# Layer 0 attention of a two-layer transformer: another order of the first slots, and later weights loaded between the query transfers

### What does this kernel compute?

```python
mod = silu(c) @ ada_w + ada_b
sh_msa, sc_msa, g_msa, sh_mlp, sc_mlp, g_mlp = split(mod, 6)
h = layer_norm(x) * (1 + sc_msa) + sh_msa
q, k, v = h @ wq, h @ wk, h @ wv                     # (heads 16, tokens 512, 9)
att = softmax(q @ k.T / 3)                           # per head, 512 x 512
x = x + g_msa * ((att @ v) @ wo + wo_b)
h = layer_norm(x) * (1 + sc_mlp) + sh_mlp
x = x + g_mlp * (gelu(h @ fc1 + fc1_b) @ fc2 + fc2_b)
```

### What was edited?

- ScalarE writes the high parts of groups 1 to 3 (split_high), and GpSimd only the low parts (six operations of nine).
- Transposes of the pairs 2 and 3 come in slots 1 and 2 (before: 2 and 3), of the pairs 4 and 5 in slots 6 and 7, behind the exponential scores (before: 5 and 6, ahead of them), of 6 and 7 in slots 8 and 9 as before.
- VectorE copies the pairs 0 and 4 to 7 to kqT, ScalarE the pairs 1 to 3.
- The second gate product moves from slot 4 to slot 5; the constant matmuls of slots 1 to 10 are 8 (before: 13).
- The first half of a group's value products is cut in two, one part ahead of the exponential scores and one behind.
- Seven loads for later stages (layer 0's second and layer 1's modulation columns in three pieces, the first feed-forward weights, layer 1's query/key/value weights and their tails) are no longer issued ahead of the query transfers: one stands behind the transfer of each odd slot from 3 to 15.

```diff
--- before.py
+++ after.py
@@ -75,16 +75,18 @@
 NGRP = U * NHG
 NQM = 3
 NPROB = 3
-KQ_SLOT = {2: 2, 3: 3, 5: 4, 6: 5, 8: 6, 9: 7}
+KQ_SLOT = {1: 2, 2: 3, 6: 4, 7: 5, 8: 6, 9: 7}
+KQ_ACT = (1, 2, 3)
+KQ_DVE = (0, 4, 5, 6, 7)
 PV_SLOT = {11: (0, 0), 12: (0, 2), 15: (1, 0), 16: (1, 2), 19: (2, 0), 20: (2, 2), 23: (3, 0), 24: (3, 2), 29: (4, 0), 30: (4, 2)}
 OT_SLOT = {13: 0, 17: 1, 21: 2, 25: 3, 31: 4}
 OS_AFTER = {6: 0, 10: 1, 14: 2, 18: 3, 24: 4}
 HEADS_SLOT, PROJ_SLOT = 27, 28
 COPY_SLOT, RES_SLOT = 26, 27
 
-FILL_SLOT = {k: 2 if k in (4, 7, 10) else 1 for k in range(1, 11)}
-FILL_SLOT.update({26: 1, 27: 1})
+FILL_SLOT = {3: 1, 4: 1, 5: 2, 7: 1, 8: 1, 9: 1, 10: 1, 26: 1, 27: 1}
 COL_SLOT = 20
+LOAD_SLOT = 3
 
 
 PV1_STEP = {5: 0, 6: 1}
@@ -93,6 +95,8 @@
 NLOW1 = 6
 SPV1 = (1 + NSPLIT + NLOW1 + NSPLIT_K, 1 + NSPLIT + NLOW1 + NSPLIT_K + 3, 1 + NSPLIT + NLOW1 + NSPLIT_K)
 SPH1 = (0, 11, 13, 15)
+NHIGH = 3
+NLOW = NSPLIT - NHIGH
 NHV = (1, 2)
 
 
@@ -193,7 +197,7 @@
 
         LN = "st ag ve y z zr zt ztr h r".split()
         ln = [{n: sem(f"ln_{n}{k}") for n in LN} for k in range(4)]
-        ATT0 = "spv spp kq_tr kq_ev k0_ev m_mm m_max part st ex pv os_ev ot on".split()
+        ATT0 = "spv sph spp kq_tr kq_ev kv_ev m_mm m_max part st ex pv os_ev ot on".split()
         a0 = {n: sem(f"{n}0") for n in ATT0}
         qm_in = [[sem(f"qm_in{b}{j}") for j in range(TU)] for b in range(NQM)]
         ATT1 = "spv sph spp kq_tr kq_ev m_mm m_max part qm_tr qm_ev st ex pv os_ev os_v ot on".split()
@@ -245,6 +249,42 @@
             eng.tensor_tensor(qd[:, :, 5], qr, qd[:, :, 1], ALU.subtract).then_inc(sem_, 1)
             eng.wait_ge(sem_, at + 6)
             eng.tensor_tensor(kd[:, :, 4], kr, kd[:, :, 2], ALU.subtract).then_inc(sem_, 1)
+
+        def split_high(act, hg, tiles):
+            qs, qd, _ = split_views(hg, 0, tiles, sp_p)
+            ks, kd, _ = split_views(hg, 1, tiles, sp_p)
+            act.activation(qd[:, :, 0:5:2], spread(qs, 3), ACT.Copy).then_inc(a0["sph"], 1)
+            act.activation(kd[:, :, 0:2], spread(ks, 2), ACT.Copy).then_inc(a0["sph"], 1)
+            act.activation(kd[:, :, 5], ks, ACT.Copy).then_inc(a0["sph"], 1)
+
+        def low_begin(pool, n, hg, tiles):
+            qs, qd, qr = split_views(hg, 0, tiles, sp_p)
+            ks, kd, kr = split_views(hg, 1, tiles, sp_p)
+            pool.wait_ge(a0["sph"], NHIGH * n + 1)
+            pool.tensor_tensor(qr, qs, qd[:, :, 0], ALU.subtract).then_inc(a0["spp"], 1)
+            pool.wait_ge(a0["sph"], NHIGH * n + 2)
+            pool.tensor_tensor(kr, ks, kd[:, :, 0], ALU.subtract).then_inc(a0["spp"], 1)
+
+        def low_middle(pool, n, hg, tiles):
+            _, qd, qr = split_views(hg, 0, tiles, sp_p)
+            _, kd, kr = split_views(hg, 1, tiles, sp_p)
+            pool.wait_ge(a0["spp"], NLOW * n + 1)
+            pool.tensor_copy(qd[:, :, 1:4:2], spread(qr, 2)).then_inc(a0["spp"], 1)
+            pool.wait_ge(a0["spp"], NLOW * n + 2)
+            pool.tensor_copy(kd[:, :, 2:4], spread(kr, 2)).then_inc(a0["spp"], 1)
+
+        def low_end(pool, n, hg, tiles):
+            _, qd, qr = split_views(hg, 0, tiles, sp_p)
+            _, kd, kr = split_views(hg, 1, tiles, sp_p)
+            pool.wait_ge(a0["spp"], NLOW * n + 3)
+            pool.tensor_tensor(qd[:, :, 5], qr, qd[:, :, 1], ALU.subtract).then_inc(a0["spp"], 1)
+            pool.wait_ge(a0["spp"], NLOW * n + 4)
+            pool.tensor_tensor(kd[:, :, 4], kr, kd[:, :, 2], ALU.subtract).then_inc(a0["spp"], 1)
+
+        def kq_copied(n):
+            if n in KQ_ACT:
+                return a0["kq_ev"], KQ_ACT.index(n) + 1
+            return a0["kv_ev"], KQ_DVE.index(n) + 1
 
         def split_group(*args):
             split_begin(*args)
@@ -314,12 +354,18 @@
             sp.dma_start(wo_t[:, :, :], wo_tails).then_inc(s["wo_in"], 16)
             sp.dma_start(w2_0[:, 0:NM0 - 1, :], w2_a).then_inc(s["w2_in"], 16)
             sp.dma_start(w2_0[0:R0 + 1, NM0 - 1, :], w2_last).then_inc(s["w2_in"], 16)
-            sp.dma_start(ada_c1, ada_cols[:, NMOD:, :]).then_inc(s["ada1_in"], 16)
-            tails_in(W_FC1, W_GATE, 3, "wf_in")
-            sp.dma_start(w1_m[:, 0:HIDP], w1[:, 0:HIDP]).then_inc(s["w1_in"], 16)
-            tails_in(W_QKV[1], W_FC1, TU, "wt1_in")
-            sp.dma_start(wq_m[:, 1, :], wqkv[:, 1, :]).then_inc(s["wq1_in"], 16)
-
+
+            def later_load(i):
+                if i < 3:
+                    sp.dma_start(ada_c1[:, i * NMOD:(i + 1) * NMOD, :], ada_cols[:, (i + 1) * NMOD:(i + 2) * NMOD, :]).then_inc(s["ada1_in"], 16)
+                elif i == 3:
+                    sp.dma_start(w1_m[:, 0:HIDP], w1[:, 0:HIDP]).then_inc(s["w1_in"], 16)
+                elif i == 4:
+                    tails_in(W_FC1, W_GATE, 3, "wf_in")
+                elif i == 5:
+                    sp.dma_start(wq_m[:, 1, :], wqkv[:, 1, :]).then_inc(s["wq1_in"], 16)
+                elif i == 6:
+                    tails_in(W_QKV[1], W_FC1, TU, "wt1_in")
 
             for k in range(NSLOT):
                 u, n, j = slot_of(k)
@@ -330,7 +376,8 @@
                     sp.wait_ge(a0["st"], 4 * (g - NQM + 1))
                 sp.dma_start_transpose(qmT0[:, g % NQM, j * P:(j + 1) * P],
                                        qk[:, 0, hg, TU * u + j, 2 * pp:2 * pp + 2, :].rearrange("p h c -> p (h c)")).then_inc(qm_in[g % NQM][j], 16)
-
+                if k % 2 and k >= LOAD_SLOT:
+                    later_load((k - LOAD_SLOT) // 2)
 
             sp.dma_start(w2_1[:, :, :], w2_e).then_inc(s["w2e_in"], 16)
             sp.dma_start(b2_row[:, :, :].rearrange("p e d -> p (e d)"), b2.partition_broadcast(P)).then_inc(s["w2e_in"], 16)
@@ -433,26 +480,26 @@
             for u in range(U):
                 pool.wait_ge(s["qk_ev"], TU * (u + 1))
                 pool.wait_ge(a0["spv"], NSPLIT * (u + 1))
-                ts = norm_tiles(0, u)
-                split_group(pool, a0["spp"], NSPLIT * u, 1, ts, ts, sp_p)
-                pool.wait_ge(a0["spp"], NSPLIT * (u + 1))
-            g2, g3 = [(pool, a0["spp"], NSPLIT * hg, hg, range(T), range(T), sp_p) for hg in range(2, NHG)]
+                low = (pool, u, 1, norm_tiles(0, u))
+                low_begin(*low)
+                low_middle(*low)
+                low_end(*low)
+                pool.wait_ge(a0["spp"], NLOW * (u + 1))
+            g2, g3 = [(pool, hg, hg, range(T)) for hg in range(2, NHG)]
+            low_begin(*g2)
             max_parts(0)
-            split_begin(*g2)
+            low_middle(*g2)
             max_parts(1)
-            split_middle(*g2)
+            low_end(*g2)
+            pool.wait_ge(a0["spp"], 3 * NLOW)
             max_parts(2)
-            split_end(*g2)
-            pool.wait_ge(a0["spp"], 3 * NSPLIT)
+            low_begin(*g3)
             max_parts(3)
-            split_begin(*g3)
+            low_middle(*g3)
             max_parts(4)
-            split_middle(*g3)
-            max_parts(5)
-            split_end(*g3)
-            pool.wait_ge(a0["spp"], 4 * NSPLIT)
-            max_parts(6)
-            for k in range(7, NSLOT):
+            low_end(*g3)
+            pool.wait_ge(a0["spp"], 4 * NLOW)
+            for k in range(5, NSLOT):
                 max_parts(k)
                 if k - 8 in range(GATED0):
                     gate_products(k - 8)
@@ -549,21 +596,24 @@
 
             modulate(0, 0)
             modulate(0, 1)
-            for t in range(T):
-                qk_out(0, t)
+            for u in range(U):
+                for t in norm_tiles(0, u):
+                    qk_out(0, t)
+                act.wait_ge(s["qk_pad"], 2)
+                act.wait_ge(s["qk_ev"], TU * (u + 1))
+                split_high(act, 1, norm_tiles(0, u))
             for t in range(T):
                 values_out(0, t)
+            split_high(act, 2, range(T))
             kq_out0(1)
+            split_high(act, 3, range(T))
             kq_out0(2)
             kq_out0(3)
             gates_out(0)
             gates_out(1)
-            kq_out0(4)
             for e in range(NSLOT):
                 u, n, cp = slot_of(e)
                 g = e // 4
-                if LAG + e in KQ_SLOT:
-                    kq_out0(KQ_SLOT[LAG + e])
                 if e % 4 == 0 and g >= NPROB:
 
                     act.wait_ge(a0["pv"], g - NPROB + 1)
@@ -707,7 +757,7 @@
                                        accum_out=cols[:, n // NMOD, n // 2 % 2, n % 2:n % 2 + 1]).then_inc(s["cols_v"], 1)
 
             def columns(k):
-                v.wait_ge(s["ada0_in" if k == 0 else "ada1_in"], 16)
+                v.wait_ge(s["ada0_in" if k == 0 else "ada1_in"], 16 if k == 0 else 48)
                 for n in range(k * NMOD, (k + 1) * NMOD):
                     column(n)
 
@@ -743,8 +793,12 @@
                 v.wait_ge(s["qk_ev"], TU * (u + 1))
                 ts = norm_tiles(0, u)
                 split_group(v, a0["spv"], NSPLIT * u, 0, ts, ts, sp_v[:, 0])
-            v.wait_ge(a0["kq_tr"], 1)
```

(49 more changed lines are left out.)

### What does the profiler show before the change?

One profiled execution on the slowest core, in us unless ns is written; L12 is line 12 of the kernel. 1 busy time (PEld: TensorE's weight loads), 2 busy tenths in 40 slices (PEclk: granted clock), 3 DMA queues, 4 the chain that ended last, 5 costly groups with the idle time before them and its releaser, 6 DMA issues.

```text
span 147.6 us, 4047 instructions; the slowest of 8 cores (146.3 to 147.6 us)
## 1 busy us (share of the span) xinstructions
PE 126.7 (86%) x1170; PEld 72.5 (49%) x1178; DVE 93.8 (64%) x250; ACT 81.0 (55%) x164; POOL 61.4 (42%) x185
## 2 busy tenths in 40 slices
PE   5769989887789889788889999989888999779993
PEld 2245544333334234353445668955245577329882
DVE  0394858756789989989573536565959872134511
ACT  4413426369898798857686040346776968310410
POOL 7284678885454222313500678068076220032000
PEclk9999999999999999999999999999999999999999
DMA  3997201001101011110149100460000000000000
GB/s 92 215 231 272 85 34 41 18 18 24 27 18 28 17 26 27 25 27 18 25 143 282 41 28 25 117 227 29 28 22 0 4 0 7 0 2 4 0 0 20
DMA packets 7465, 8.30 MB, mean 56 GB/s; under 512 B 5366, under 2 KB 6156, under 8 KB 7120
## 3 DMA queue, kind: packets, MB, share of 16 engines
q1 hardware_dynamic: 7444, 8.04, 19.8%
HBM read 6.92 MB, written 0.07 MB: 47 GB/s over the span
## 4 chain that ended last, share of the span: by engine, by line
PE 57%; DVE 13%; issue 12%; ACT 7%; POOL 4%; DMA 3%; DVEq 0%; SPq 0%; POOLq 0%; ACTq 0%
PE ps L1098 6%; PE ps L940 5%; PE ps L1076 4%; PE ps L1055 4%; DVE nmx L787 4%; ACT arena L573 4%; PE ps L1402 4%; PE ps L1155 3%; PE ps L1365 3%; DMA X<-in_x 3%; PE ps L965 3%; PE ps L1299 3%; PE ps L1039 2%; POOL rstd L350 2%; PE ps L975 2%
## 5 line engine op out<-in xcount | busy, mean ns | idle before, releaser
L787 DVE TENSOR_REDUCE nmx<-ps 128x2 f32<-128x1024 f32 x32 | 38.4, 1220 | 7.1 <-PE ps L1055 6.9
L573 ACT ACTIVATE arena<-ps 128x512 f32<-128x512 f32 x64 | 34.8, 596 | 8.9 <-PE ps L1076 7.2
L940 PE MATMUL ps<-warm 128*128 128x512 bf16 x72 | 21.5, 405 | 2.6 <-DVE warm L722 1.6
L1098 PE MATMUL ps<-arena,vS 128*32 128x256 f32 x256 | 16.7, 384 | 1.0 <-DVE o_tok L755 0.6
L1076 PE MATMUL ps<-qmT,kqT 64*128 64x256 bf16 x128 | 12.6, 271 | 3.8 <-ACT arena L573 3.7
L401 POOL CAST qk<-nmx 128x2 bf16<-128x2 f32 x32 | 6.1, 192 | 21.2 <-DVE nmx L787 20.8
L1055 PE MATMUL ps<-kqT 64*128 64x512 bf16 x64 | 12.6, 385 | 1.1 <-DVE kqT L747 0.5
L940 PEld LDWEIGHTS ps<-warm 128*128 128x128 bf16 x80 | 7.5, 105 | 11.5 <-issue 8.1
L350 POOL TENSOR_TENSOR rstd<-ve,minus_half 128x2 f32<-128x2 f32 (+1 forms) x7 | 4.9, 697 | 18.3 <-DVE ve L670 18.3
L514 ACT ACTIVATE hT<-ps,ab_b,ab_a 128x256 f32<-128x256 f32 (+1 forms) x6 | 3.3, 546 | 13.9 <-PE ps L947 8.9
L1098 PEld LDWEIGHTS ps<-arena,vS 128*32 128x32 f32 x256 | 7.1, 109 | 7.0 <-issue 4.1
(11 more groups left out here) (193 smaller groups left out, 237.2 us busy)
## 6 DMA issues: line engine op xcount, KB each, us to landing
w<-in_w_e SPq DMA_DIRECT2D x1, 1296.0 KB, 9.2
w_m<-in_w SPq DMA_DIRECT2D x1, 1152.0 KB, 17.6
w_m<-in_ada_cols SPq DMA_DIRECT2D x1, 870.0 KB, 9.4
w_tail<-in_w_tails SPq DMA_DIRECT2D x4, 153.3 KB
qmT<-qk SPq DMA_TRANSPOSE x32, 2.3
wq_m<-in_wqkv SPq DMA_DIRECT2D x2, 216.0 KB, 8.2
w_m<-in_w SPq DMA_DIRECT2D x1, 320.0 KB, 12.8
arena<-in_ada_cols SPq DMA_DIRECT2D x1, 290.0 KB, 5.3
```

The lines of the kernel that those rows point to most:

```text
L573: act.activation(prob0[:, g % NPROB, 2 * (n % 2) + hh, 2 * cp:2 * cp + 2, :].rearrange("p c q -> p (c q)"), ps[:, EX_BANK + v % NEX, :], A ...
L787: v.tensor_reduce(nmx[:, k, :], ps[:, b:b + 2, :], AX.X, ALU.max, negate=True).then_inc(a0["m_max"], 1)
L940: mm(ps[:, bank, :], warm[:, 0:P], warm[:, :], start=True, stop=True)
L1098: last = mm(ps[RG * h:RG * (h + 1), PV_BANK[g], 0:SU], vS[:, hg, c, h, :], prob0[:, g % NPROB, h, c, :], start=(c == 0), stop=(c == T - 1) ...
```

### How fast was the old version?

| what | us |
|---|---|
| median of 3 runs (all: 150.72, 151.27, 155.19) | 151.27 |
| the profiled execution, its own time | 149.13 |
| its span, slowest core | 147.6 |
| spans of the 8 cores | 146.3 to 147.6 |
| VectorE busy in the span | 93.8 |
| ScalarE busy | 81.0 |
| TensorE matmul busy | 126.7 |
| GpSimd busy | 61.4 |

### What happened to the run time?

The kernel now needs 2.9% more time.

| kernel | us, median | runs |
|---|---|---|
| before | 151.00 | 4 (149.30 to 155.19) |
| after | 154.91 | 4 (153.89 to 155.71) |

The ratio of after to before is 1.029, 95% interval 1.018 to 1.041: slower, where 148.7 us, and so a gain, was forecast; whether it is slower by over 2% the interval leaves open. The profiled execution took 155.33 us, with spans of 150.7 to 153.8 us over the cores, and the mean granted clock was 0.965 to 0.989 where it had been 0.998 to 1.0.

What follows compares the result with a forecast made beforehand. Early attention slots were taken to wait for TensorE, held behind ScalarE's copies; later ones were bound by TensorE and ScalarE. Slot 10's 1.5 us plus 0.8 us gave 2.3 us off 151.0: 148.7 us, range 146.7 to 151.2.

Steps and rivals of the forecast that it cites:

- slower by over 2%: Whole kernel: the outcome of a time over 2% longer than before, given a chance of 0.06.
- the 1.02 us wait before slot 4: Layer 0's attention: earlier transposes 2 and 3 were to remove this wait for score matmuls, worth 1.0 us.
- start the exponentials 2.5 us sooner: Layer 0's attention: with transposes 4 and 5 behind the first exponential scores, the first exponential was to come about 2.5 us sooner.
- 2.3 us at the end: Whole kernel: the summed gain forecast, off an undisturbed 151.0 us.
- VectorE's copies: Slots 6 to 9: copies 4 to 7 on VectorE at about 0.69 us each, 2.8 us added.
- slot 10: Layer 0's attention: this slot was to start near 35.2 instead of 36.70 us, 1.5 us sooner.
- the 0.8 us added for the exponentials and the value products: Layer 0's attention: gain from exponentials not sharing ScalarE with three copies and half-products filling a TensorE wait, 0.8 us.
- Later slots keep their pace: Later slots of layer 0's attention: bound by TensorE and ScalarE, their pace unchanged, everything after simply shifting.
- 0.6 us for each of seven loads: Query transfers: strongest contrary case, each load delaying the following exponentials, 4.2 us lost against 2.3 won, 152.9 us.
- six slots of room: Query transfers: a distance of about six slots, some 7 us, was to leave room for most of the loads' delay.
- the loads' price, 4.2 us: Query transfers: total loss if all seven loads delayed the exponentials, set against 2.3 us won.

### Why was the prediction wrong?

The kernel took 154.9 us instead of 151.0 because of the later loads that now stand between the query transfers, above all five loads of weight tails, each of 17 rows: with these five alone moved ahead of the transfers it took 148.4 us, where the kernel before took 150.2 in the same call.

**What was right: the new order.** It was said that moving the transposes and copies would take the 1.02 us wait before slot 4 away, start the exponentials 2.5 us sooner, and be worth 2.3 us at the end. The trace after has slot 13 18.6 us behind slot 0 where it was 21.1, a gain of 2.5. With the loads ahead of the query transfers and the 17-row tails loaded as 16 rows and one, the new order gave 147.82 against 150.0 us, 2.2 us, and slot 31 started 45.5 us behind slot 0 instead of 47.6. The terms of this part held or came out somewhat better: slot 4 waited 0.26 us, VectorE's copies took 0.68 us each, the first exponential came 7.6 us behind slot 0 instead of 10.5 (2.9 us sooner where 2.5 was said), slot 10 14.25 us instead of 16.05 (1.8 us sooner where 1.5 was said), and the 0.8 us added for the exponentials and the value products came as 0.7 us between slots 10 and 13. "Later slots keep their pace" held within 0.4 us (from slot 17 to 31 21.3 us against 20.9).

**Where it failed: the loads between the query transfers.** The prediction saw this way, priced it at 0.6 us for each of seven loads (152.9 us), and dismissed most of it: a transfer lands after 2.3 us, and six slots of room, some 7 us, lie between it and its use. That step failed: in the kernel after, on core 0, the queries of slot 12 were ready at 39.1 us and landed at 48.6, 9.5 us later, and TensorE waited 3.7 us for them and those of slot 13. Three things were missed.

1. *Seven loads were taken as alike, and by their bytes.* The main cause of the outcome is the five loads of the tails, 185 of 1,591 KB. With them alone moved ahead of the transfers the kernel took 148.4 us (one run); with all in place 154.9. Moving the 216 KB load ahead instead left 156.2 (one run). A tail load has 17 rows. While such loads drain, the trace shows a steady 26 GB/s at under a tenth of the DMA engines' time, packets of 2,560 B one at a time, and 130 KB (three loads) at 26 GB/s take 5.0 us; the first transfer behind them landed after 6.4 us instead of 2.3. With 16 rows and one row in place of 17 the steady 26 GB/s was gone, and the time against the kernel before went from 1.029 (154.9 us) to 1.018 (152.8 us). The Trainium skill, page "DMA: Bandwidth & Descriptors", section "Why a DMA increments its semaphore by 16 and not by 1", says that a DMA runs on the largest number of engines up to 16 that divides the slowest dimension of both sides. By that rule 17 rows would run on one engine and 16 on sixteen; the traces agree, with a steady 26 GB/s, one packet at a time, for the one form and bursts of up to 230 GB/s for the other. Before the change the same loads had their backlog too (the first transfers, issued from 21.3 to 22.6 us, landed after up to 5.7 us, so by about 28), but the exponentials did not start before 29.8 to 31.2 us (by core).

2. *The room was counted in slots, not on SyncE.* Transfers and loads are issued by one in-order queue. A transfer takes it 1.19 us (two take 2.38), a scan on VectorE 1.16. So SyncE has no time to spare in the first slots, and each load (0.6 us, three tails 1.1 to 1.3 us) pushes all later transfers back. In the kernel after it issued with hardly a pause from 22.2 us on, and in slot 12 its transfer left 3 us after the queries were ready (39.1 and 42.15 us on core 0). The next transfer, of slot 13, left SyncE 2.7 us late where it had been 0.1, and landed after 5.4 us where it had been 2.2 (medians of the cores): of the 5.7 us by which its queries came later, SyncE's lateness made 2.6 and the landing 3.1. With the tails as 16 rows and one in place, where no steady 26 GB/s is left, it left 3.9 us late and the kernel took 152.8 us, 1.018 of the kernel before; with five issues of 16 rows 2.7 us late and 152.0 us, 1.020; with no tail issue 1.5 us late and 148.4 us. The waits for transfers were 3.45, 2.95 and 1.15 us (median of the cores). Since ten issues and five give the same time against the kernel before, how much of the time the number of issues makes, beside the bytes of the same loads, is not settled.

3. *A stop of TensorE costs twice.* Behind the waits of 3.0 to 5.2 us the granted clock fell to 0.50 (1.2 GHz) on all eight cores, by the mean clock of 0.976 for some 7 us of 152 (0.024 x 152 / 0.5, an estimate for the whole span, in which some cores also had short falls elsewhere), and 16 value matmuls took 1.93 instead of 1.07 us. From slot 17 to slot 31 the kernel after took 27.2 us against 21.3 with no load and no 17-row backlog in the way. Of these 5.9 us the waits for transfers are 3.4 to 5.6 us by core, median 4.3; the rest, some 1.6 us, fits the slower clock and was not measured apart. The new order with whole tails ahead shows the same on a smaller scale: a core that waited 1.28 us, with the clock at 0.50 behind it, lost 2.1 us up to slot 13; one that waited 1.20 us, with the clock at 1.0, lost 0.9.

**How it adds up.** The change gave 2.5 us up to slot 13 and lost 6.3 from there to slot 31; 3.8 us are left over there, and the median time rose by 3.9 (151.00 to 154.91). The loads alone, in the old order, cost 6.3 us (156.46 against 150.17), and the order alone, with the loads ahead as they were, gained only 1.35 (148.82 against 150.17), since the first exponentials then met the backlog of the 17-row loads (0.6 to 1.7 us on seven of the eight cores). The stated range ended at 151.2 and did not hold this; the loads' price, 4.2 us, stood only as a case apart, and the chance given to "slower by over 2%" was 0.06. That this case's 152.9 us came nearer was luck in part: it spread 0.6 us evenly over seven loads, while the harm came from the tails and from SyncE's queue.

### What carries over to other kernels?

Before a load is put among small transfers that something waits for, look at its shape and not only its bytes: loads of 17 rows ran here at 26 GB/s, one packet at a time, and the transfers issued behind them waited; loads of 16 rows did not do this. Count an in-order DMA queue as an engine of its own, with its time per issue against the time per slot. And price a stop of TensorE at more than its length if it is long enough to bring the clock down.

### What was not expected of the hardware?

A DMA issue is not a fixed cost: behind the three 17-row loads the pair of transfers that had taken SyncE 2.4 us took 6.0 us to issue (with the 216 KB load out of the way, four took 8.9 us). The longest single issue was 2.7 to 4.7 us by core, and 1.7 to 2.3 us with the tails as 16 rows and one; so the slow loads also held up the queue that issues, and all loads behind them. And less in the way made it worse: with the 216 KB load moved ahead (one run), waits of 4.7 to 7.5 us replaced those of 3.4 to 5.6. Why is open.
